# Cached keys fetched as 32 x 32 blocks straight from the cache and turned by VectorE, in a one-core kernel of four residual blocks

## What was changed

The fetch of a page becomes two. The keys of a page (32 tokens x 128 values) are fetched so that partition 32 j + t holds values 32 j to 32 j + 31 of token t, that is, 128 runs of 32 float32 (128 bytes); the values of a page are fetched as 32 runs of 512 bytes. VectorE then turns all 32 x 32 blocks of the step's keys with one instruction, ScalarE takes the high part from that, and GpSimd (VectorE before) the low part. TensorE's four transposes for each step go. In their place, between the scores of heads 1 and 2, stands half of the projection of the new keys and values, and the rest of that projection now stands ahead of the projection of the queries. GpSimd's rotation waits for the squares of the queries, which ScalarE now makes after those of the key.

```diff
-        kv_in = [at("kv_in0", 200704, [P, KC - 1, 2 * D], F32), at("kv_in1", 204800, [P, KC - 1, 2 * D], F32)]
+        v_in = [at("v_in0", 200704, [P, KC - 1, D], F32), at("v_in1", 202752, [P, KC - 1, D], F32)]
+        k_in = [at("k_in0", 204800, [P, L], F32), at("k_in1", 206848, [P, L], F32)]
+        kT_raw = at("kT_raw", 64000, [P, L], F32)
...
                 sp.load(page_regs, pages[0:1, bass.ds(b * NPP, NPP)])
+                pages_of = [one(sp.snap(r, min_val=0, max_val=PAGES - 1)) for r in page_regs]
                 if n is not None:
                     sp.wait_ge(s_kt, n - 1)
+                for j, page in enumerate(pages_of):
+                    sp.dma_start(k_in[u][:, cut(j, PAGE)],
+                                 ap["kv"][page, :, one(g), 0:D].rearrange("o a g (j n) -> (o g j) a n", n=PAGE),
+                                 ).then_inc(s_kd[u], 16)
+                if n is not None:
                     sp.wait_ge(s_vl, n - 1)
-                for j in range(NPP):
-                    page = sp.snap(page_regs[j], min_val=0, max_val=PAGES - 1)
-                    sp.dma_start(kv_in[u][cut(j % PPC, PAGE), j // PPC, :],
-                                 ap["kv"][one(page), :, one(g), :].rearrange("o k g n -> (o k) (g n)"),
-                                 ).then_inc(s_kvd[u], 16)
+                for j, page in enumerate(pages_of):
+                    sp.dma_start(v_in[u][cut(j % PPC, PAGE), j // PPC, :],
+                                 ap["kv"][page, :, one(g), D:].rearrange("o k g n -> (o k) (g n)")).then_inc(s_vd[u], 16)
...
+            def keys(n):
+                gp.wait_ge(s_kth, n + 1)
+                gp.tensor_tensor(kTl[:, 0:L], kT_raw[:], f32(kTh[:, 0:L]), ALU.subtract).then_inc(s_ktl, 1)
...
@@ GpSimd, step
+                keys(n)
                 rotate(n, 1 - u)
...
@@ ScalarE
             def keys(n):
                 act.wait_ge(s_kt, n + 1)
-                copy(kTh[:, 0:L], ps[:, 7, :]).then_inc(s_kth, 1)
+                copy(kTh[:, 0:L], kT_raw[:]).then_inc(s_kth, 1)
...
@@ VectorE
-            def keys(n):
-                dve.wait_ge(s_kth, n + 1)
-                lo(kTl[:, 0:L], ps[:, 7, :], kTh[:, 0:L]).then_inc(s_ktl, 1)
+            def keys(n, u):
+                dve.wait_ge(s_kd[u], (n // 2 + 1) * (16 * NPP))
+                if not is_step(n, 0):
+                    dve.wait_ge(s_ktl, n)
+                dve.transpose(kT_raw[:], k_in[u][:]).then_inc(s_kt, 1)
...
                 masked(0)
                 masked(1)
+                if not last:
+                    keys(n, 1 - u)
                 masked(2)
...
@@ TensorE
-            def turn_keys(n, u):
-                pe.wait_ge(s_kvd[u], (n // 2 + 1) * (16 * NPP))
-                for c in range(KC - 1):
-                    ins = pe.transpose(ps[:, 7, cut(c)], kv_in[u][:, c, 0:D], ident[:])
-                ins.then_inc(s_kt, 1)
...
                     if h == 2 and not last:
-                        pe.wait_ge(s_acc, n)
-                        turn_keys(n, 1 - u)
+                        project_kv(n, g, is_row(b, B - 1), (0, 1))
...
-                    project(n, g, is_row(b, B - 1))
+                    project_kv(n, g, is_row(b, B - 1), (2, 3))
+                    project_q(n)
```

More of the change, by code:

```diff
@@ L210, in cond_resid_kernel @@
         s_wol, s_wop = sem("wo_lo"), sem("wo_lo_by_pool")
-        s_kvd = [sem("kv_loaded0"), sem("kv_loaded1")]
+        s_kd = [sem("k_loaded0"), sem("k_loaded1")]
+        s_vd = [sem("v_loaded0"), sem("v_loaded1")]
         s_xsh, s_xsl = sem("xs_hi"), sem("xs_lo")
@@ L216, in cond_resid_kernel @@
         s_kab, s_ks, s_kr = sem("k_rope_terms"), sem("k_rope_sum"), sem("k_rotated")
-        s_kt, s_kth, s_ktl = sem("kT_cached"), sem("kT_hi_ready"), sem("kT_lo_ready")
+        s_kt, s_kth, s_ktl = sem("k_blocks_turned"), sem("kT_hi_ready"), sem("kT_lo_ready")
         s_knt, s_knh, s_knl = sem("kT_new"), sem("kT_new_hi"), sem("kT_new_lo")
@@ L225, in cond_resid_kernel @@
         s_pn = sem("prob_ready")
-        s_ptt = [sem(f"pT_ready{c}") for c in range(KC)]
+        s_ptt = sem("pT_ready")
         s_pth = [sem(f"pT_hi_ready{c}") for c in range(KC)]
-        s_ptl = [sem(f"pT_lo_ready{c}") for c in range(KC)]
+        s_ptl = sem("pT_lo_ready")
         s_pv, s_oth, s_otl = sem("attended"), sem("oT_hi_ready"), sem("oT_lo_ready")
@@ L507, in rotate @@
                 form_wait(gp)
-                gp.wait_ge(s_vh, n + 1)
+                gp.wait_ge(s_sq, n + 1)
                 gp.tensor_scalar(meansq[:], sumsq[:], 1.0 / D, EPS, ALU.mult, ALU.add).then_inc(s_ms, 1)
@@ L518, in rotate @@
                 gp.tensor_tensor(q_rot[:], q_a[:], q_b[:], ALU.add).then_inc(s_qr, 1)
-                gp.tensor_tensor(v[u][1][:, 0:KC - 1, :], kv_in[u][:, :, D:], f32(v[u][0][:, 0:KC - 1, :]),
+                gp.tensor_tensor(v[u][1][:, 0:KC - 1, :], v_in[u][:], f32(v[u][0][:, 0:KC - 1, :]),
                                  ALU.subtract).then_inc(s_vl, 1)
+            def keys(n):
+                gp.wait_ge(s_kth, n + 1)
+                gp.tensor_tensor(kTl[:, 0:L], kT_raw[:], f32(kTh[:, 0:L]), ALU.subtract).then_inc(s_ktl, 1)
             def split_wq(g):
@@ L534, in _ @@
             rotate(0, 0)
+            keys(0)
             xs_lo(1, 1)
@@ L698, in keys, with project @@
                 act.wait_ge(s_kt, n + 1)
-                copy(kTh[:, 0:L], ps[:, 7, :]).then_inc(s_kth, 1)
+                copy(kTh[:, 0:L], kT_raw[:]).then_inc(s_kth, 1)
             def values(n, u):
-                act.wait_ge(s_kvd[u], (n // 2 + 1) * (16 * NPP))
-                copy(v[u][0][:, 0:KC - 1, :], kv_in[u][:, :, D:])
-            def project(n, u, with_values=False):
+                act.wait_ge(s_vd[u], (n // 2 + 1) * (16 * NPP))
+                copy(v[u][0][:, 0:KC - 1, :], v_in[u][:]).then_inc(s_vh, 1)
+            def project(n, u):
+                act.wait_ge(s_kv, n + 1)
+                if not is_step(n, 0):
+                    act.wait_ge(s_sq, n)
+                    act.wait_ge(s_ms, n)
+                act.activation(junk[:, QH, :], ps[:, 5, 0:D], ACT.Square, accum_out=sumsq[:, QH:QH + 1])
+                copy(v[u][0][:, KC - 1, :], ps[:, 5, D:2 * D])
+                values(n, u)
                 act.wait_ge(s_q, n + 1)
-                if not is_step(n, 0):
-                    act.wait_ge(s_vh, n)
-                    act.wait_ge(s_ms, n)
                 for h in range(QH):
@@ L714, in project @@
                 ins.then_inc(s_sq, 1)
[L715 to L719, removed]
             def queries(n):
@@ L737, in _ @@
             xs_hi(0, 0, xs0)
-            project(0, 0, True)
-            keys(0)
+            project(0, 0)
             for b in range(B):
@@ L773, in step @@
                     keys(n)
-                    values(n, 1 - u)
                     project(n, 1 - u)
@@ L778, in step @@
                         queries(n)
-                    act.wait_ge(s_ptt[c], n)
+                    act.wait_ge(s_ptt, n * KC - (KC - 1 - c))
                     copy(pTh[:, c, :], ps[:, c % 4, :]).then_inc(s_pth[c], 1)
@@ L1061, in _ @@
             mask_of(0, 0, 0)
+            rope_k(0, 0, 0)
             rope_q(0, 0)
-            rope_k(0, 0, 0)
+            keys(0, 0)
             finish_key(0)
-            keys(0)
             queries(0)
@@ L1119, in step @@
                     mask_of(n, shifted(b, 1), 1 - u)
-                    keys(n)
+                    rope_k(n, shifted(b, 1), 1 - u)
                     rope_q(n, shifted(b, 1))
-                    rope_k(n, shifted(b, 1), 1 - u)
                 for c in range(KC):
@@ L1130, in step @@
                     dve.wait_ge(s_pth[c], n)
-                    lo(pTl[:, c, :], ps[:, c % 4, :], pTh[:, c, :]).then_inc(s_ptl[c], 1)
+                    lo(pTl[:, c, :], ps[:, c % 4, :], pTh[:, c, :]).then_inc(s_ptl, 1)
                 if last:
@@ L1325, in _, with project_kv @@
                     mm3(ps[:, bank, :], both(w2, 1, cut(k)), both((hgh, hgl), halves(t)), False, True).then_inc(s_l1, 1)
-            def turn_keys(n, u):
-                pe.wait_ge(s_kvd[u], (n // 2 + 1) * (16 * NPP))
-                for c in range(KC - 1):
-                    ins = pe.transpose(ps[:, 7, cut(c)], kv_in[u][:, c, 0:D], ident[:])
-                ins.then_inc(s_kt, 1)
-            def project(n, g, new_weights, xs=xs):
-                pe.wait_ge(s_xsl, n + 1)
-                for c in range(C):
+            def project_kv(n, g, new_weights, chunks, xs=xs):
+                if 0 in chunks:
+                    pe.wait_ge(s_xsl, n + 1)
+                for c in chunks:
                     if new_weights and c in WQ_VECTOR:
@@ L1340, in project, with project_q @@
                         pe.wait_ge(s_wqp, g + 2)
+                    ins = mm3(ps[:, 5, 0:2 * D], both(xs, c), both((wqh, wql), c, slice(QH * D, QKV)),
+                              c == 0, c == C - 1)
+                if C - 1 in chunks:
+                    ins.then_inc(s_kv, 1)
```

(11 more changed lines are left out.)

## What the kernel has to compute

```python
q = jnp.einsum('bsd,ed->bse', x, Wq).reshape(bsz, seqlen, HQ, D)
k = jnp.einsum('bsd,ed->bse', x, Wk).reshape(bsz, seqlen, HK, D)
v = jnp.einsum('bsd,ed->bse', x, Wv).reshape(bsz, seqlen, HK, D)
q = _rope(_rmsnorm(q, q_norm_w), pos)
k = _rope(_rmsnorm(k, k_norm_w), pos)
kc = k_cache[block_table].reshape(bsz, L, HK, D)   # 16 pages of 32 tokens
vc = v_cache[block_table].reshape(bsz, L, HK, D)
k_all = jnp.concatenate([kc, k], axis=1)
v_all = jnp.concatenate([vc, v], axis=1)
...
scores = jnp.einsum('bqhd,bkhd->bhqk', q, k_all) * SCALE
probs = jax.nn.softmax(jnp.where(valid, scores, -1e+30), axis=-1)
o = jnp.einsum('bhqk,bkhd->bqhd', probs, v_all).reshape(bsz, seqlen, HQ * D)
return jnp.einsum('bse,de->bsd', o, Wo)
```

## Where the time went without the edit

| | |
|---|---|
| time, median of 3 runs | 1426.88 us (1426.64 to 1427.27) |
| the profiled execution's own time | 1426.95 us |
| its span | 1425.2 us |
| TensorE matmuls, busy | 1401.5 us, 98% of the span |
| VectorE, busy | 1031.9 us, 72% |
| ScalarE, busy | 846.4 us, 59% |
| GpSimd, busy | 639.4 us, 45% |
| DMA packets of the main queue | 62,294, 80.80 MB, 18.5% of 16 engines |
| granted TensorE clock | 0.995 |

### One profiled run, no edit

One profiled execution on the slowest core, in us unless ns is written; L12 is line 12 of the kernel. 1 busy time (PEld: TensorE's weight loads), 2 busy tenths in 40 slices (PEclk: granted clock), 3 DMA queues, 4 the chain that ended last, 5 costly groups with the idle time before them and its releaser, 6 DMA issues.

```text
span 1425.2 us, 27967 instructions
## 1 busy us (share of the span) xinstructions
PE 1401.5 (98%) x8000; PEld 1224.9 (86%) x8000; DVE 1031.9 (72%) x2306; ACT 846.4 (59%) x2138; POOL 639.4 (45%) x700
## 2 busy tenths in 40 slices
PE   7999999999999999999999999999999999999998
PEld 6888877788988888899888888888888888889887
DVE  4544423987788778877887788778777877787777
ACT  3644211565676667666765676667566666666654
POOL 0000004465455455555555555456545555555542
PEclk9999999999999999999999999999999999999999
DMA  8011302111121113111311121113111311111225
GB/s 184 30 44 44 120 21 94 59 28 33 32 106 30 32 32 104 30 29 29 103 29 29 29 103 30 31 32 104 31 32 32 104 30 31 41 48 31 69 79 177
DMA packets 62330, 81.25 MB, mean 57 GB/s; under 512 B 18517, under 2 KB 54998, under 8 KB 59094
## 3 DMA queue, kind: packets, MB, share of 16 engines
q1 hardware_dynamic: 62294, 80.80, 18.5%
HBM read 78.64 MB, written 2.10 MB: 57 GB/s over the span
## 4 chain that ended last, share of the span: by engine, by line
PE 88%; DVE 6%; issue 2%; ACT 2%; SPq 1%; DMA 1%; POOL 0%; DVEq 0%; POOLq 0%; ACTq 0%
PE ps L1163 25%; PE ps L1164 24%; PE ps L1165 24%; PE ps L1413 10%; PE ps L1351 2%; PE ps L1331 1%; DVE wq_lo L810 1%; DVE prob L1088 1%; DMA b_in<-in_b_up 1%; PE ps L1180 1%; DVE w_lo L810 1%; PE ps L1355 0%; ACT b_up L572 0%; ACT wq_hi L572 0%; PE ps L1257 0%
## 5 line engine op out<-in xcount | busy, mean ns | idle before, releaser
L551 POOL TENSOR_SCALAR prob<-prob,row_inv 128x640 f32<-128x640 f32 x256 | 211.9, 840 | 261.9 <-DVE row_inv L1096 257.4
L1088 DVE CUSTOM_DVE_ANT_0 prob<-ps,row_mask,neg_scale 128x640 f32<-128x640 f32 x256 | 222.8, 881 | 144.0 <-PE ps L1165 144.0
L766 ACT ACTIVATE prob<-prob,neg_max 128x640 f32<-128x640 f32 x256 | 212.6, 831 | 115.5 <-DVE neg_max L1088 115.5
L810 DVE TENSOR_TENSOR pT_lo<-ps,pT_hi 128x512 fp32r<-128x512 f32 x320 | 206.8, 678 | 2.5 <-ACT pT_hi L572 2.5
L572 ACT ACTIVATE pT_hi<-ps 128x512 fp32r<-128x512 f32 x320 | 170.4, 602 | 32.5 <-PE ps L1413 32.5
L1163 PE MATMUL ps<-kT_hi,qT_hi 128*128 128x320 f32 x512 | 165.3, 323 | 8.5 <-DVE neg_max L1088 6.5
L1163 PE MATMUL ps<-wq_hi,xs_hi 128*128 128x512 f32 (+1 forms) x512 | 173.3, 338 | 0.1
L1164 PE MATMUL ps<-wq_lo,xs_hi 128*128 128x512 f32 (+1 forms) x512 | 172.8, 338 | 0.0
L1165 PE MATMUL ps<-wq_hi,xs_lo 128*128 128x512 f32 (+1 forms) x512 | 172.0, 336 | 0.0
L1413 PE MATMUL ps<-ident,prob 128*128 128x128 f32 x1280 | 161.2, 273 | 1.8 <-POOL prob L551 1.8
L1165 PE MATMUL ps<-kT_hi,qT_lo 128*128 128x320 f32 x512 | 159.1, 311 | 0.0
(11 more groups left out here) (227 smaller groups left out, 3357.7 us busy)
## 6 DMA issues: line engine op xcount, KB each, us to landing
kv_in<-in_kv SPq DMA_DIRECT2D x1024, 32.0 KB, 1.8
wq_in<-in_wq SPq DMA_DIRECT2D x8, 1536.0 KB, 7.5
w_in<-in_w SPq DMA_DIRECT2D x9, 1024.0 KB, 6.0
wo_in<-in_wo SPq DMA_DIRECT2D x8, 1024.0 KB, 4.9
w_up_in<-in_w_up SPq DMA_DIRECT2D x10, 512.0 KB, 3.4
w_dn_in<-in_w_dn SPq DMA_DIRECT2D x4, 704.0 KB, 4.0
out_y<-y SPq DMA_DIRECT2D x8, 256.0 KB, 4.3
xT<-in_xT SPq DMA_DIRECT2D x3, 512.0 KB, 5.9
```

Source lines behind the costliest of these rows:

```text
L551: gp.tensor_scalar(prob[:, h, :], prob[:, h, :], row_inv[:, h:h + 1], 1.0, ALU.mult, ALU.mult).then_inc(s_pn, 1)
L766: act.activation(prob[:, h, :], prob[:, h, :], ACT.Exp, bias=neg_max[:, h:h + 1], scale=-1.0, accum_out=row_sum[:, h:h + 1]).then_inc(s_e, 1)
L810: return dve.tensor_tensor(out, in_, f32(hi), ALU.subtract)
L1088: dve.tensor_tensor_reduce(out=prob[:, h, :].rearrange("p (k n) -> p k n", k=2), in0=ps[:, bank:bank + 2, 0:KHALF], in1=row_mask[u][:].rea ...
```

## Expected

TensorE set the end before; SyncE's issues would bound the kernel after, 32 x 0.58 + 1.6 = 20.1 us a step, 2.8 us excess over 63 steps adding 178 us, with the transposes' 28 us lost in waits: 1605 us, between 1480 and 1900.

## On the chip

Run time went up by 26.4%.

| | before | after |
|---|---|---|
| time, median | 1427.08 us | 1804.09 us (1802.17 to 1805.43) |
| ratio after / before | | 1.2639 (95% interval 1.2617 to 1.2661) |
| span of the profiled execution | 1425.2 us | 1801.8 us |
| TensorE matmuls, share of the span | 98% | 84% |
| SyncE's share of the chain of waits | 1% | 68% |

The page of the kernel after: the main DMA queue, and the chain that ended last by engine and by line. L405 is the key fetch, L411 the value fetch, L400 the load of the page numbers; SPq is SyncE's queue.

A forecast was written before the change was run, and what follows sets the result against it.

The forecast's parts named there:

- SyncE's issues: SyncE, issuing every fetch, becomes the limit with 32 issues a step, about 20 us each step; +178 us over 63 steps.
- the price of a key issue: In SyncE's step: every issue, key or value, priced at 0.58 us, the interval between the old kernel's fetches.
- 2.8 us: Claimed excess of SyncE's 20.1 us over the old step, making +178 us over 63 steps.
- the 1.6 us between the issues of two steps: In SyncE's step: the term added to 32 x 0.58 us, giving 20.1 us.
- the forecast's own 10.4 us of work a step: SyncE's own work in the old kernel's step: 17.15 us less its longest wait for a free buffer, 6.8 us.
- The packets as a second limit: DMA engines: if value blocks spread key packets over 4 engines only, 22 us a step, time past 1720 us; chance one in three.
- 42 ns a packet: DMA engines: price per packet, completions included, from 624 packets taking 20.7% of 16 engines for 8 us.
- The 28 us of TensorE's transposes: TensorE: four key transposes leave the chain in 63 steps, 0.44 us each time; in the 1605 us they fall into waits.
- 1399 us: Strongest faster case: shared page registers bring an issue to 0.45 us or less, SyncE fits the step, TensorE keeps its 28 us.
- an operation more: GpSimd gains one subtraction; the forecast gave it no cost in time.
- a mere change of order: TensorE: the projection moving into the transposes' place only changes its order; no cost given.

## Looking back

### Why the prediction was wrong

It forecast 1605 us and the kernel took 1804 us, inside the stated range but with more than twice the forecast loss (377 us against 178 us).

- **Main cause of the outcome: SyncE's issues.** Right in kind. The forecast said that twice as many fetches would make SyncE, which issues them one after the other, the limit. After the change SyncE is 68% of the chain of waits, and its work sets a step of attention at 22.7 us, against 17.15 us before; 63 steps of 5.5 us more are 348 us of the 377 us. With 12 of the 32 issues a step taken away, and each of the small key packets left, the time fell from 1804 to 1438 us; with the fetch of before and all else of the change it was 1436 us.
- **The step that failed: the price of a key issue.** For SyncE's work in a step the sum took 0.58 us, the interval of the old fetches, for all 32 issues. A value issue came cheaper, every 0.51 us, but a key issue every 0.80 us, since the instruction itself took 0.549 us and not 0.316 us. The sum of a step was to be 32 x 0.58 + 1.6 = 20.1 us and is 16 x 0.80 + 16 x 0.51 + 1.96 = 22.9 us by these intervals; the timeline shows 22.67 us. Two smaller slips stand in that sum: 20.1 us is 2.95 us above the 17.15 us of a step, not 2.8 us, which makes 186 us and 1613 us; and for the 1.6 us between the issues of two steps, which measured 1.96 us, the forecast's own 10.4 us of work a step leave only 10.4 - 16 x 0.58 = 1.1 us. With the keys fetched in plain rows, by as many issues as in the change, the time fell from 1804 to 1537 us: 267 us of the 377 us are the pattern's.
- **What makes that issue long** is a source that doesn't reduce to one stride between its rows. It isn't the number of runs or their shortness: 128 runs of 128 bytes at one stride took 0.333 us an issue (1567 us), 32 rows of 512 bytes at two strides 0.686 us (1936 us). The change cuts each token into four blocks, tokens at one stride and blocks at another. Why two strides took 0.54 to 0.69 us, with 4, 32 and 8 steps in the outer one, was not settled.
- **The packets as a second limit**, to which the forecast gave one chance in three with a time past 1720 us: it would have been right about the time for a wrong reason. With the same key packets and fewer issues the kernel took 1438 us, so the packets don't set the time. The warning's condition was that a key fetch lands on four engines only, and that seems to be so: the same 128 runs fetched token by token made 209,750 packets in the main queue against 197,462, 12 more for each of the 1024 key fetches, as if sixteen engines reported completion there and four here. What failed was its price. It took 42 ns a packet from a stretch of 1 KB rows; over 24 us of the kernel after, 2986 packets, most of them of 128 bytes, took 11.0% of 16 engines, 14 ns each. By that price a step's 2048 key packets need about 7 us on four engines (an estimate), not 22 us. The Trainium skill (DMA: Bandwidth & Descriptors, Specifications) says that a transfer needs at least 512 bytes for line rate, because smaller ones are read, modified and written back; that this didn't set the time here, the 1438 us with all the small packets left show.
- **The 28 us of TensorE's transposes.** The change saves TensorE its key transposes, 28 us in all. In the forecast these fall into TensorE's waits, which fits its busy share of 84% after the change (98% before), and come back as 1399 us if SyncE fitted into the step. That second half is wrong: in both runs where SyncE fitted, the kernel took 1436 and 1438 us, more than the 1426 us of before. The 10 us more are close to the 12.0 us that TensorE's matmuls wait for new weights at 7 group ends, because the projection that took the transposes' place asks for them earlier. And the step stayed at 17.17 us, as the chain now runs from scores over GpSimd to the rotated queries and back. Two things on it are new, and no run separates them: GpSimd's new subtraction (1.27 us, of which 1.20 us fill a wait that it had there before), and the projection, which holds TensorE between the heads for 0.71 us where the transposes took 0.41 us. The forecast named both, the one as an operation more and the other as a mere change of order; that they lie on a chain with no room wasn't worked out.

The Trainium skill (Perfetto Trace Analysis, What "DMA-bound" means) lists the issuing engine's sequencer as one of the things that a DMA-bound kernel can be bound on, seen as a track full of DMA slices; the trace agrees in the main: of a step of 22.67 us the DMA instructions take 13.8 us (16 x 0.549 + 16 x 0.316), and with the addresses formed between them 20.5 us. The same section says that large descriptors are what matters for it. Here the measurement decides otherwise: runs of 512 bytes at two strides had a longer issue than runs of 128 bytes at one, 0.686 us against 0.333 us.

### What to carry to other kernels

Count the issues of the engine that starts DMAs as work of its own: the interval between neighbours in its timeline (address arithmetic included), times their number in a step, against the step. Take that interval from a fetch whose source has the same form, since the instruction alone took 0.54 to 0.69 us here for a source of two strides and 0.32 to 0.38 us for one of one stride. And before work is moved from the busy engine to an idle one, follow the idle one's chain: GpSimd was busy 45% of the span before, yet with the old fetch put back its path from probabilities to queries ran without a pause above 0.17 us, and the 28 us that TensorE was to save didn't come.

### What the runs showed of the hardware that was not expected

- The duration of a DMA's issue depends on the form of the source: 0.316 us for 32 rows of 512 bytes at one stride, 0.333 us for 128 rows of 128 bytes at one stride, 0.377 us in the median for 128 rows of 512 bytes at one stride (four neighbouring pages), 0.549 us for 4 x 32 rows of 128 bytes at two strides, 0.538 us for 32 x 4 of them, 0.686 us for 8 x 4 rows of 512 bytes.
- Packets of 128 bytes took the DMA engines less time each than those of 1 KB: 14 ns on average in a stretch of mostly 128-byte packets, against 42 ns in one of 1 KB rows and completions. Three times the packets for the same 80.8 MB came to 17.0% of a span of 1801.8 us (306 us for each engine on average) against 18.5% of 1425.2 us (264 us).
- TensorE's granted clock, which has the levels 2.4 and 1.2 GHz, was 0.91 of full speed on average in the attention stage of the kernel after (300 to 1730 us), a mix of both levels, and 1.00, nearly always the higher one, in that of before (300 to 1360 us): in the first it stood idle 266 of 1430 us, in the second 7 of 1060 us. Its matmuls took 1517.5 us after and 1401.5 us before, though 256 fewer ran. That isn't where the time went, since TensorE is 12% of the chain after.
